# Attention of a post-norm transformer layer: from 64x128 to 64x32 tiles of the TensorE array

**Profiler page.** One profiled execution on the slowest core, in us unless ns is written; L12 is line 12 of the kernel. 1 busy time (PEld: TensorE's weight loads), 2 busy tenths in 40 slices (PEclk: granted clock), 3 DMA queues, 4 the chain that ended last, 5 costly groups with the idle time before them and its releaser, 6 DMA issues.

```text
span 2261.0 us, 48866 instructions; the slowest of 8 cores (2250.0 to 2261.0 us)
## 1 busy us (share of the span) xinstructions
PE 2120.8 (94%) x17712; PEld 1054.5 (47%) x17712; DVE 821.1 (36%) x1018; ACT 1938.1 (86%) x2050; POOL 119.1 (5%) x125
## 2 busy tenths in 40 slices
PE   3999999999798999999999999999999999999598
PEld 1455455545244545545344545455344545554243
DVE  1345344455576654122242222222343221132532
ACT  0799899989888999999999999999999999999000
POOL 0000010000010000000110000010120000010300
PEclk9999999999999999999999999999999999999899
DMA  9765565345766552333401111244211112242247
GB/s 164 172 137 128 115 156 136 90 110 124 193 193 172 173 154 99 99 125 104 106 15 40 52 52 59 92 127 118 71 25 52 43 43 76 90 133 90 64 162 247
DMA packets 117444, 248.68 MB, mean 110 GB/s; under 512 B 51424, under 2 KB 51680, under 8 KB 116192
## 3 DMA queue, kind: packets, MB, share of 16 engines
q1 hardware_dynamic: 113760, 224.59, 35.9%
q0 software_dynamic: 3456, 20.97, 4.6%
HBM read 218.26 MB, written 35.65 MB: 112 GB/s over the span
## 4 chain that ended last, share of the span: by engine, by line
PE 64%; ACT 19%; issue 6%; DMA 6%; DVE 4%; SPq 1%; ACTq 0%; POOL 0%; another core or an unknown queue 0%; DVEq 0%; POOLq 0%
PE psO L732 27%; ACT PT L765 19%; PE psF L638 16%; PE psS L706 10%; PE psS L683 5%; PE psS L708 5%; PE psF L683 2%; DMA wq<-qout 2%; DMA gscr<-gacc 1%; DMA Wk_sb<-Wk 1%; DMA grow<-gscr 1%; DVE x L806 1%; SPq L470 0%; DMA Wch<-W 0%; ACTq L764 0%
## 5 line engine op out<-in xcount | busy, mean ns | idle before, releaser
L765 ACT ACTIVATE PT<-psS 128x1024 bf16<-128x1024 f32 x2048 | 1936.7, 1036 | 157.6 <-PE psS L708 136.9
L732 PE MATMUL psO<-PT,V 64*128 64x512 bf16 x8192 | 1321.6, 378 | 11.5 <-DVE o_sb L896 10.6
L706 PE MATMUL psS<-Q,K 64*128 64x512 bf16 x2048 | 770.6, 376 | 39.7 <-ACT PT L765 17.5
L708 PE MATMUL psS<-Q,K 64*128 64x512 bf16 x2048 | 779.8, 381 | 0.0
L732 PEld LDWEIGHTS psO<-PT,V 64*128 64x128 bf16 x8192 | 499.9, 94 | 379.3 <-issue 138.1
L706 PEld LDWEIGHTS psS<-Q,K 64*128 64x128 bf16 x2048 | 190.7, 93 | 459.3 <-issue 412.6
L638 PE MATMUL psF<-x1T,ring 64*128 64x512 bf16 x1536 | 303.2, 377 | 6.2 <-DVE hT L809 5.4
L638 PE MATMUL psF<-ring,hT 64*128 64x512 bf16 x1536 | 277.8, 376 | 1.0 <-DVE hT L809 1.0
L903 DVE RECIPROCAL rec<-o_sb 64x128 f32<-64x128 f32 x256 | 215.5, 903 | 4.5
L708 PEld LDWEIGHTS psS<-Q,K 64*128 64x128 bf16 x2048 | 191.1, 93 | 39.3 <-issue 2.3
L809 DVE TENSOR_SCALAR hT<-psF,b1c 128x512 bf16<-128x512 f32 x106 | 74.7, 746 | 338.7 <-PE psF L638 328.5
(11 more groups left out here) (69 smaller groups left out, 800.6 us busy)
## 6 DMA issues: line engine op xcount, KB each, us to landing
ring<-wq SPq DMA_DIRECT2D x192, 512.0 KB, 3.4
Wch<-W SPq DMA_DIRECT2D x128, 512.0 KB, 6.4
wq<-qout SPq DMA_DIRECT2D x64, 256.0 KB, 5.4
Q<-qs SPq DMA_DIRECT2D x64, 128.0 KB, 4.2
x<-x POOLq DMA_DIRECT2D x16, 512.0 KB, 10.5
y<-x SPq DMA_DIRECT2D x16, 512.0 KB, 3.6
xT<-xT POOLq DMA_DIRECT2D x4, 1024.0 KB, 35.7
qs<-stg SPq DMA_DIRECT2D x32, 128.0 KB, 3.5
```

Of the source, the lines that this page charges most:

```text
L706: e.matmul(psS[:, at:at + 512], K[0:64, g * 128:g * 128 + 128], Q[0:64, q:q + 512], start=True, stop=True, tile_position=(0, 0))
L708: e.matmul(psS[:, at + 512:at + 1024], K[64:128, g * 128:g * 128 + 128], Q[64:128, q:q + 512], start=True, stop=True, tile_position=(64, 0 ...
L732: return e.matmul(psO[:, half * 512:half * 512 + 512], V[lo:lo + 64, v:v + 128], PT[lo:lo + 64, at:at + 512], start=(g == 0 and side == 0 ...
L765: e.activation(PT[:, (s % PTR) * 1024:(s % PTR) * 1024 + 1024], psS[:, (s % 2) * 1024:(s % 2) * 1024 + 1024], AF.Exp, scale=SOFT_SCALE).th ...
```

**Timings so far.**

| | before |
|---|---|
| median time of 3 runs | 2299.6 us |
| span of the profiled execution | 2261.0 us |
| TensorE matmul busy | 2120.8 us (94%), 17712 instructions |
| TensorE weight load busy | 1054.5 us (47%) |
| ScalarE busy | 1938.1 us (86%), 2050 instructions |
| VectorE busy | 821.1 us (36%) |
| chain that ended last | PE 64%, ACT 19% |
| mean granted TensorE clock of a core | 0.983 to 0.987 |

**Reference program.**

```python
Q = (x @ Wq + bq) * scale
K = (x @ Wk + bk) * scale
V = x @ Wv + bv
Qr = jnp.transpose(Q.reshape(B * H, dk, L), (0, 2, 1))
Kr = K.reshape(B * H, dk, L)
w = jnp.matmul(Qr, Kr)
w = jax.nn.softmax(w.astype(jnp.float32), axis=-1).astype(w.dtype)
Vr = jnp.transpose(V.reshape(B * H, dv, L), (0, 2, 1))
a = jnp.matmul(w, Vr).reshape(B, L, D)
return a @ Wo + bo
...
h = jax.nn.relu(jnp.einsum('bsd,fd->bsf', x, Wq1) + b1)
out = jnp.einsum('bsf,df->bsd', h, Wq2) + b2
```

**Change tried.** Every matmul inside the attention phase now uses a tile of 64 rows by 32 columns of the array, so eight tiles (2 row halves by 4 column quarters) instead of two. Scores and filler slots go from two matmuls of 64x128 to eight of 64x32, 512 moving columns each. A query tile is 512 queries instead of 1,024: 32 steps each, 64 query tiles in all, and a step's two banks of scores still hold two sets of 128 keys by 512 queries. The values of one step are 16 matmuls of 256 columns on 32 columns of V and 8 matmuls of 256 columns on 32 columns of ones; each row half has its own bank of psO, values in its first 256 columns, sums in its last 256. VectorE adds the two banks, swaps and adds the quarters of the sums, inverts and multiplies. Wq and bq are reordered on the way in. ScalarE's exponential carries its wait itself, and its wait on the value counter goes.

```diff
-NP = 8
-STEPS = 64
+NP = 16
+STEPS = 32
+QSTEPS = 64
+PIECES = 4
...
-def value_units(s):
-
-
-    out = []
-    for p in ((s - 3) // STEPS - 1, (s - 3) // STEPS):
-        r = s - STEPS * p
-        if not (0 <= p < NB * NP and 5 <= r <= STEPS + 2):
-            continue
-        if r < 7:
-            out += [(p, 0, r - 5), (p, 1, r - 5)]
-        else:
-            g, second = (r - 3) // 2, (r - 3) % 2
-            out.append((p, g, (g + 1 + second) % 2))
-    return out
+def value_step(p, g):
+
+    return STEPS * p + (4 + g if g < 2 else 6 if g < 4 else 7 if g < 6 else g + 2)
+
+
+assert all(value_step(0, g) < g + PTR for g in range(STEPS))
+VALUES = {}
+for unit in range(NB * NP * STEPS):
+    VALUES.setdefault(value_step(unit // STEPS, unit % STEPS), []).append((unit // STEPS, unit % STEPS))
 
 
 def value_count(p, g):
 
-    return 2 * (32 * p + g) + 2 + (g == 0)
+    return STEPS * p + g + 1
...
-                def one(tile, kc, upper, out):
-                    lo = 64 * upper
-                    st, mv_ = OPERANDS[kind](G, tile, kc, lo, lo + 64)
-                    first = k == 0
-                    return e.matmul(out, st, mv_, start=first, stop=(k == n - 1), tile_position=(lo, 0))
+                def pair(kc, outs):
+                    w = 128 // PIECES
+                    for c in range(PIECES):
+                        for upper in range(2):
+                            tile, out = outs[upper]
+                            lo = 64 * upper
+                            st, mv_ = OPERANDS[kind](G, tile, kc, lo, lo + 64)
+                            last = e.matmul(out[w * c:w * c + w, :], st[:, w * c:w * c + w], mv_,
+                                            start=(k == 0), stop=(k == n - 1), tile_position=(lo, w * c))
+                    return last
...
-                    if side == 0:
-                        if k == 0:
-                            group_wait(G, 0)
-                        one(0, kc, 0, X)
-                        if k == 0:
-                            group_wait(G, 1)
-                        last = one(1, kc, 1, Y)
-                    else:
-                        one(0, kc, 1, X)
-                        last = one(1, kc, 0, Y)
+                    if k == 0:
+                        group_wait(G, 1)
+                    last = pair(kc, ((0, X), (1, Y)) if side == 0 else ((1, Y), (0, X)))
...
-                p, r = s // STEPS, s % STEPS
-                h, g, half = p // NP, r // 2, r % 2
-                if r == 0:
-                    e.wait_ge(sQ[p % QR], 32 * (p // QR + 1))
-                if p % NP == 0 and h >= 1 and r % 16 == 0:
-                    e.wait_ge(sK[r // 16], 16 * h)
+                p, g = s // STEPS, s % STEPS
+                h, pq = p // NP, s // QSTEPS
+                if s % QSTEPS == 0:
+                    e.wait_ge(sQ[pq % QR], 32 * (pq // QR + 1))
+                if p % NP == 0 and h >= 1 and g % 8 == 0:
+                    e.wait_ge(sK[g // 8], 16 * h)
                 if s == 0:
                     e.wait_ge(vEv, 2 * NPRO)
                 if s >= 2:
                     e.wait_ge(aExp, s - 1)
-                at, q = (s % 2) * 1024, (p % QR) * 1024 + half * 512
-                e.matmul(psS[:, at:at + 512], K[0:64, g * 128:g * 128 + 128], Q[0:64, q:q + 512],
-                         start=True, stop=True, tile_position=(0, 0))
-                e.matmul(psS[:, at + 512:at + 1024], K[64:128, g * 128:g * 128 + 128], Q[64:128, q:q + 512],
-                         start=True, stop=True, tile_position=(64, 0)).then_inc(pS, 1)
-
-            side_now, done_units = [0], [0]
-
-            def values(p, g, side):
-
+                at, q = (s % 2) * 1024, (pq % QR) * 1024 + (p % 2) * 512
+                w = 128 // PIECES
+                for c in range(PIECES):
+                    for u in range(2):
+                        k = g * 128 + w * c
+                        last = e.matmul(psS[w * c:w * c + w, at + 512 * u:at + 512 * u + 512],
+                                        K[64 * u:64 * u + 64, k:k + w], Q[64 * u:64 * u + 64, q:q + 512],
+                                        start=True, stop=True, tile_position=(64 * u, w * c))
+                last.then_inc(pS, 1)
+
+            def values(p, g):
 
                 h, m, fb = p // NP, g // 8, g % 8
-                if g == 0 and side == 0:
-                    if p >= 1:
-                        e.wait_ge(vO, p)
+                if g == 0 and p == 0:
+                    e.wait_ge(vInit, 2)
+                if g == 0 and p >= 1:
+                    e.wait_ge(vO, p)
                 if p % NP == 0 and h >= 1 and fb == 0:
-                    e.wait_ge(sV[m], 32 * h)
+                    e.wait_ge(sV[m], 16 * h)
                 if p == NB * NP - 1 and g >= 30:
-                    e.wait_ge(aExp, STEPS * p + 2 * g + 2)
-                if side != side_now[0]:
-                    e.wait_ge(pV, done_units[0])
-                    side_now[0] = side
-
-                def one(half, odd, upper):
-                    lo = 64 * upper
-                    v = ((2 * m + odd) * 8 + fb) * 128
-                    at = ((2 * g + half) % PTR) * 1024 + odd * 512
-                    return e.matmul(psO[:, half * 512:half * 512 + 512],
-                                    V[lo:lo + 64, v:v + 128], PT[lo:lo + 64, at:at + 512], start=(g == 0 and side == 0 and odd == 0),
-                                    stop=(g == 31 and side == 1 and odd == 1), tile_position=(lo, 0))
+                    e.wait_ge(aExp, STEPS * p + g + 1)
+
+                def weights(u, odd, half):
+                    at = ((STEPS * p + g) % PTR) * 1024 + odd * 512 + half * 256
+                    return PT[64 * u:64 * u + 64, at:at + 256]
 
                 for odd in range(2):
-                    one(0, odd, side)
-                    last = one(1, odd, 1 - side)
+                    v = fb * 512 + (2 * m + odd) * 64
+                    for half in range(2):
+                        for part in range(2):
+                            at = 64 * half + 32 * part
+                            for u in range(2):
+                                e.matmul(psO[at:at + 32, 512 * u:512 * u + 256],
+                                         V[64 * u:64 * u + 64, v + 32 * part:v + 32 * part + 32],
+                                         weights(u, odd, half),
+                                         start=(g == 0 and odd == 0), stop=(g == STEPS - 1 and odd == 1),
+                                         tile_position=(64 * u, at), skip_group_check=True)
+                for half in range(2):
+                    for odd in range(2):
+                        at = 64 * half + 32 * odd
+                        for u in range(2):
+                            last = e.matmul(psO[at:at + 32, 512 * u + 256:512 * u + 512], ones[64 * u:64 * u + 64, :],
+                                            weights(u, odd, half), start=False, stop=(g == STEPS - 1),
+                                            tile_position=(64 * u, at), skip_group_check=True)
                 last.then_inc(pV, 1)
...
-                e.wait_ge(pS, s + 1)
-                if s >= PTR:
-                    e.wait_ge(pV, value_count((s - PTR) // STEPS, (s - PTR) % STEPS // 2))
                 e.activation(PT[:, (s % PTR) * 1024:(s % PTR) * 1024 + 1024],
                              psS[:, (s % 2) * 1024:(s % 2) * 1024 + 1024], AF.Exp, scale=SOFT_SCALE
-                             ).then_inc(aExp, 1)
+                             ).then_inc(aExp, 1).wait_op(pS, s + 1, "sem-ge")
...
-                e.wait_ge(pV, STEPS * (p + 1))
+                e.wait_ge(pV, value_count(p, STEPS - 1))
                 if p >= 1:
-                    e.wait_ge(vMul, 2 * p)
-                e.tensor_copy(o_sb[:, 0:512], psO[:, 0:512])
-                e.tensor_copy(o_sb[:, 512:1024], psO[:, 512:1024]).then_inc(vO, 1)
+                    e.wait_ge(vMul, p)
+                e.tensor_copy(o_sb[:, :], psO[:, 0:512]).then_inc(vHalf, 1)
+                e.wait_ge(vHalf, p + 1)
+                e.tensor_tensor(o_sb[:, :], psO[:, 512:1024], o_sb[:, :], ALU.add).then_inc(vO, 1)
+
+            def swap_quarters(p):
+
+                e.wait_ge(vO, p + 1)
+                for q in range(4):
+                    a, b = 32 * q, 32 * (q ^ 1)
+                    e.tensor_copy(t_sb[a:a + 32, :], o_sb[b:b + 32, 256:512]).then_inc(vSwap, 1)
+
+            def add_quarters(p):
+
+                e.wait_ge(vSwap, 4 * (p + 1))
+                e.tensor_tensor(u_sb[:, :], o_sb[:, 256:512], t_sb[:, :], ALU.add).then_inc(vSum, 1)
 
             def invert(p, k):
 
+                e.wait_ge(vSum, p + 1)
+                c = k * (256 // RECS)
+                e.reciprocal(rec[:, c:c + 256 // RECS], u_sb[:, c:c + 256 // RECS]).then_inc(vRec, 1)
+
+            def divide(p):
+
+                e.wait_ge(vRec, RECS * (p + 1))
+                e.tensor_tensor(AP(A2, (p % NP) * 32, [[4096, 128], [512, 8], [1, 32]]),
```

(87 more changed lines are left out.)

**Effect.** The edit cost 38.1% of the run time.

| | before | after |
|---|---|---|
| median time, each 4 runs | 2294.7 us | 3160.0 us |
| ratio, 95% interval | | 1.381 (1.362 to 1.400) |
| span of the profiled execution | 2261.0 us | 3158.0 us |
| TensorE instructions (matmul + weight load) | 35,424 | 170,130 |
| packets of the instruction queue (16 KB each) | 153 | 675 |

The account below looks back on a forecast made before the run. TensorE's array (0.78 us) and ScalarE (0.86 us) were taken to bound a step; 135 to 255 us saved, up to 30 us charged for handovers, 170 us net off 2,299.6 gave 2,130 us, range 2,040 to 2,400.

Parts of the forecast that it names:

- Eight tiles stream together: Attention on TensorE: values need 1.5 pair slots instead of 2, so a step needs 3.62 x 0.215 = 0.78 us.
- I take 0.86 to 0.92 as the new step: Attention: new step length in us, 0.065 to 0.125 us less than before, over 2,048 steps.
- The way to the other side: Attention: about 41 matmuls a step, each with a weight load; at 0.027 us a pair, 1.11 us a step; slower, chance 0.33.
- ScalarE keeps up with a step of 0.86 us: Attention's exponentials: ScalarE has kept up with a step of 0.86 us, and no faster step was known.
- the 135 to 255 us of the sum: Attention: total gain claimed from a step shorter by 0.065 to 0.125 us, times 2,048 steps.
- Handing the bank of values (psO) to VectorE 64 times instead of 32: Attention: the bank's handover happens 64 times instead of 32, charged with up to 30 us of loss.

**Why the prediction was wrong.**

The prediction was 2,130 us, faster than the 2,299.6 us from which it started; measured were 3,160 us.

**The main cause: the engine's program didn't arrive fast enough.** The change turned 35,424 weight loads and matmuls into 170,130, 82 a step instead of 16.5. They come to the core in packets of 256 instructions, one at a time, at least 3.34 us and in the middle 3.97 us apart. TensorE stops about every 256 instructions and goes on 1.4 us (median) after a packet has landed. So the fetch alone needs 82 / 256 x 3.97 us = 1.27 us a step, where the array asked for 0.76 us in a step with one filler. Measured were 1.30 us a step while other transfers were light (55 GB/s) and 1.49 to 1.56 us while they moved 90 to 98 GB/s; "issue", a stop of TensorE for nothing that the profile names, is 27% of the chain that ended last. What shows the cause: with the very same instructions and a quarter of the columns, the kernel took 3,104 us, and each head of attention the same as in the changed kernel within 2% (786, 757, 664, 663 us against 799, 765, 666, 671 us), with a third less busy time in TensorE and at half its clock. With 19% fewer instructions in the same tiles, the multiplication by ones left out in all but the first step of a query tile, it took 2,742 us; with scores and filler in four or two matmuls instead of eight (65 and 56.6 instructions a step) 2,689 and 2,561 us, although these pay for changes of tile size.

**Eight tiles stream together: right.** The prediction had 3.62 slots of 0.215 us, 0.78 us of array time a step; a slot is the time of two large matmuls side by side, or of eight small ones, with 512 columns. Where instructions were at hand, a step with one filler took 0.76 us for 3.5 slots. Outside pauses of more than 0.3 us the attention fell from 1,812 to 1,668 us. This gain was real and was lost, seven times over, to 1,020 us of new pauses.

**"I take 0.86 to 0.92 as the new step": this step failed.** It took the dearer of array and ScalarE as the bound and left out a third, the supply of instructions, which set the step at 1.30 to 1.56 us. Before, that was invisible, with 13 us between packets. The page of the kernel before had the row that leads there, 153 packets of 16 KB in the instruction queue; 82 instructions in the predicted 0.86 to 0.92 us would have meant a packet of 256 every 2.7 to 2.9 us, where the trace held none closer than 8.0 us. That 1.0 us of transport would be followed by another 1.4 us before TensorE goes on, and that no packet starts until at least 1.0 us after that, only the trace after shows.

**The way to the other side: right in kind, wrong in size and place.** It was said that if a load and its matmul needed 0.027 us, the kernel would take about 2,550 us. The price was 2,901 us / (2,048 x 41.2) = 0.034 us a pair. But the pair isn't slow in the engine: in bursts a pair goes every 0.76 / 40 = 0.019 us. The distances of 0.01 and 0.03 us between weight loads, on which the choice was based, are those of instructions that had already arrived, and tell nothing of the supply. The rows shown with the prediction hold the 0.01 us alone; the 0.03 us come from the load just before them:

```profile
1003.37 0.09 PEld L706 LDWEIGHTS psS<-Q,K 64*128 64x128 bf16 x1 [0.33 <-issue]
```

**ScalarE keeps up with a step of 0.86 us: too low a floor.** The rows showed TensorE in steps of 0.86 us, not ScalarE. Two exponentials never start less than 0.903 us apart, before or after, so 2,048 of them need 1,850 us. Even with free instructions the attention could have won at most 2,026 - 1,850 = 176 us; of the 135 to 255 us of the sum, what lies above that was never to be had.

**Handing the bank of values (psO) to VectorE 64 times instead of 32, charged with up to 30 us: harmless.** TensorE waited 7.5 us in all for it, 10.6 us before.

What stays open: the records show the 1.4 us between a landing and the next instruction, and at least 1.0 us (median 1.5 us) from there to the next packet, but not what fills them. No run kept the instructions and sped up their supply; the cause rests on the time staying when the columns went, on its falling with the count, and on the packets' beat. That heavier transfers stretch the distance is read from the heads of the same trace, and no run changed the transfers alone. Some 40 us of the kernel with only 64x64 tiles, which took about 190 us more than the kernel before, are unexplained.

**What to carry to other kernels.**

Count the instructions of the densest engine per microsecond, not only its columns: here 256 per 3.97 us, 64 a microsecond, was what TensorE got, and less while transfers were heavy; at 49 a microsecond, with all tiles 64x64, pauses still showed. Splitting one matmul into four column tiles leaves the array's time as it is and multiplies the program by four, so a split has to shorten the array's work by more than the instructions cost. Wide operands elsewhere save instructions, but a mix of tile sizes costs too: each change of size took 0.11 us here. No split tried here paid: the best, all tiles 64x64, took 8% more than the kernel before, and small tiles for the values alone 13% more. An engine that pauses in the middle of a group of like instructions, about every 256 of them, with no releaser but the profile's "issue", is probably waiting for its program: the records of the instruction queue's packets tell.

**What the runs showed of the hardware that was not expected.**

- Instruction packets came one at a time, on the slowest core of no kernel here less than 3.23 us apart (3.34 us in the changed one), and TensorE went on 1.40 us (median) after one had landed.
- A stop doesn't gather packets: while TensorE waited 11.5 us for other data (until 1,333.6 us of the changed kernel) none started, and the next came 5.0 us after TensorE had gone on.
- Eight tiles of 64x32 keep the pace of two of 64x128: eight matmuls of the scores in 0.23 us, two in 0.22 us.
- A change between tiles of 64x128 and 64x32 holds TensorE 0.10 to 0.12 us, in either direction.
- With the same instructions and a quarter of the columns the granted clock was 0.50 (1.2 GHz) in all four heads, against 0.91 to 0.99 in the changed kernel, and the time hardly moved. The first two heads were slower than the last two at this one clock as well (757 to 786 us against 663 to 664 us).
- Exponentials of 128x1024 out of PSUM start 0.903 us apart at the least, though one is shown as 1.02 us long.
